# Prologue and first batch of a cross-attention and FFN kernel: other engines and another order for the preparatory work

## What was changed

The constant product bk Wq was four TensorE products with bk spread over columns; now VectorE sums the four chunks of Wq, each scaled by its bk column, and one TensorE product with a matrix of ones adds up the partitions, placed between G tiles 1 and 2 of the first batch. M is accumulated with all hi hi products of a chunk first, then lo hi, then hi lo (the last chunk goes tile by tile as before). The rows of the first norm are written by ScalarE (0, 1) and VectorE (2, 3); the transposed tiles get four banks and are converted in the order 0, 2, 1, 3. In the first batch the conversions of the context come later on ScalarE, the four dots with u come behind the last lo part of G on VectorE, and three lo parts of the FFN weights move from VectorE to GpSimd, where the order of the remaining work is changed as well. Three of twelve warming products go. Cut to its core:

```diff
-WARMING_PRODUCTS = 12
+WARMING_PRODUCTS = 9
...
+        ones, u_sums = spare[:, 2, P:2 * P], spare[:, 3, :]
...
-        bank_xnT = bank_s[:3] + bank_s[:1]
-        bank_t_in, bank_t_out, bank_bk = bank_s[1], bank_s[2], bank_s[3]
+        XNT_ORDER = (0, 2, 1, 3)
+        bank_xnT = bank_s
+        bank_t_in, bank_t_out, bank_bk = bank_s[2], bank_s[1], bank_s[3]
...
-            sp.dma_start(bk_col[:, :], bk_column).then_inc(bk_col_in, DMA)
             for c in range(NT):
                 load_wqk(c)
                 if c < 2:
                     load_x(0, 0, 2 * c)
                     load_x(0, 0, 2 * c + 1)
+            sp.dma_start(bk_col[:, :], bk_column).then_inc(bk_col_in, DMA)
...
-            sp.wait_ge(u_done, 1)
+            sp.wait_ge(u_summed, NT)
...
-            act.wait_ge(warmed, 1)
-            for j in range(NT):
-                norm_of_x(0, 0, j, first=True)
-            for c in range(NT):
+
+            act.wait_ge(offset_set, 1)
+            for j in range(2):
+                act.activation(row[:, j, :], x_sb[:, 0, j, :], ACT.Identity, bias=offset[:, j:j + 1],
+                               scale=rstd[:, j:j + 1]).then_inc(first_xn_set[0], 1)
+
+            def hi_of_m(c):
                 act.wait_ge(m_done, c + 1)
                 act.activation(m_hi[:, c, :], bank_m[c][:, :], ACT.Identity).then_inc(m_hi_set, 1)
-                act.wait_ge(first_xnT_done, c + 1)
-                act.activation(xnT_hi[:, :, tile(c)], spread(bank_xnT[c]), ACT.Identity).then_inc(xnT_hi_set, 1)
-
+
+            def first_hi_of_xn(n):
+                j = XNT_ORDER[n]
+                act.wait_ge(first_xnT_done, n + 1)
+                act.activation(xnT_hi[:, :, tile(j)], spread(bank_xnT[j]), ACT.Identity).then_inc(xnT_hi_set, 1)
+
+            hi_of_m(0)
+            first_hi_of_xn(0)
+            hi_of_m(1)
+            first_hi_of_xn(1)
+            first_hi_of_xn(2)
+            first_hi_of_xn(3)
+            hi_of_m(2)
+            hi_of_m(3)
...
-            act.wait_ge(ctx_in, DMA)
-            hi_of_ctx(0, 0)
-            hi_of_ctx(0, 1)
...
-                    hi_of_ctx(0, 2)
-                    hi_of_ctx(0, 3)
+                    act.wait_ge(ctx_in, DMA)
+                    hi_of_ctx(0, 0)
+                    hi_of_ctx(0, 1)
                     act.wait_ge(bq_products, NT + 1)
                     act.activation(bq_rows, bq_rows, ACT.Identity, accum_out=bqbk[:, :]).then_inc(g_bias_set, 1)
                     act.wait_ge(t_done, 2)
                     act.activation(t_out, bank_t_out[0:STACK, :], ACT.Identity).then_inc(t_hi_set, 1)
                 hi_of_g(1)
                 if first:
+                    hi_of_ctx(0, 2)
+                    hi_of_ctx(0, 3)
                     hi_of_wv(0)
...
+            def los_of_wf():
+                for n, (w, rows, columns) in enumerate(((W11, 0, 0), (W21, 1, 0), (W22, 1, 1))):
+                    pool.wait_ge(wf_hi_set, n + 1)
+                    pool.tensor_tensor(wf_lo[:, w, :, :], w_quarter(wfT_raw, rows, columns), full(wf_hi[:, w, :, :]),
+                                       ALU.subtract).then_inc(wf_lo_set, 1)
...
+                    los_of_wf()
                     pool.wait_ge(bias_in, 2 * DMA)
-                for j in range(NT):
-                    add_bv(b, slot, j)
-                if first:
+                    add_bv(b, slot, 0)
+                    add_bv(b, slot, 1)
                     los_of_wf_sums()
-                    for c in range(NT):
-                        lo_of_xn(b + 1, c)
+                    add_bv(b, slot, 2)
+                    add_bv(b, slot, 3)
+                    lo_of_xn(b + 1, 0)
+                    lo_of_xn(b + 1, 1)
+                    rstd_of_x1(b, 0)
+                    lo_of_xn(b + 1, 2)
+                    rstd_of_x1(b, 1)
+                    lo_of_xn(b + 1, 3)
+                    rstd_of_x1(b, 2)
                     q_dot_bk_of(b + 1, next_slot)
+                    rstd_of_x1(b, 3)
                 else:
+                    for j in range(NT):
+                        add_bv(b, slot, j)
...
-                for j in range(NT):
-                    rstd_of_x1(b, j)
+                if not first:
+                    for j in range(NT):
+                        rstd_of_x1(b, j)
...
-            dve.wait_ge(bk_col_in, DMA)
-            dve.wait_ge(ident_set, 2)
-            for c in range(NT):
-                dve.tensor_scalar(bk_wide[:, c, :], ident[:, :], 0.0, bk_col[:, c:c + 1], ALU.mult, ALU.add
-                                  ).then_inc(bk_spread, 1)
...
+            for j in range(2, NT):
+                dve.tensor_scalar(row[:, j, :], x_sb[:, 0, j, :], rstd[:, j:j + 1], offset[:, j:j + 1],
+                                  ALU.mult, ALU.add).then_inc(first_xn_set[1], 1)
...
+            lo_of_m(0)
+            first_lo_of_xn(0)
+            lo_of_m(1)
+            first_lo_of_xn(1)
+            first_lo_of_xn(2)
+            first_lo_of_xn(3)
+            lo_of_m(2)
+            lo_of_m(3)
+            for half in first_xn_set:
+                dve.wait_ge(half, 2)
+            dve.sem_inc(xn_set, NT)
+
+            def sum_of_u(e):
+                wq_rows, bk_rows_ = wq_raw[:, e, :], bk_col[:, e:e + 1]
+                if e == 0:
+                    dve.wait_ge(bk_col_in, DMA)
+                    dve.tensor_scalar(u_sums, wq_rows, bk_rows_, None, ALU.mult).then_inc(u_summed, 1)
+                else:
+                    dve.wait_ge(u_summed, e)
+                    dve.scalar_tensor_tensor(u_sums, wq_rows, bk_rows_, u_sums, ALU.mult, ALU.add
+                                             ).then_inc(u_summed, 1)
+
+            def rows_of_u():
+                dve.wait_ge(u_done, 1)
+
+                dve.wait_ge(t_done, 1)
+                dve.tensor_copy(u_rows[:, :], bank_bk[:, :]).then_inc(u_set, 1)
+                dve.tensor_reduce(sum_u[:, :], bank_bk[:, :], AX_X, ALU.add).then_inc(u_set, 1)
+                dve.wait_ge(u_set, 2)
...
+                    dve.wait_ge(wf_lo_set, 3)
...
-                    dve.wait_ge(u_set, 2)
-                    first_dot(0, 0)
-                    first_dot(0, 1)
+                    for e in range(NT):
+                        sum_of_u(e)
                     dve.wait_ge(g_bias_set, NT)
...
-                else:
-                    first_dot(0, 2)
                 lo_of_g(1)
                 if first:
+                    rows_of_u()
                     lo_of_t()
...
-                    first_dot(0, 3)
+                    lo_of_g(3)
+                    for j in range(NT):
+                        first_dot(0, j)
                     for j in range(NT):
                         stats_of_next(j)
                 means_of_next()
                 dot_of_next(1, spare[:, 1, :])
-                lo_of_g(3)
-                if first:
+                if not first:
+                    lo_of_g(3)
+                else:
                     wf_sums()
...
-                    lo_of_wf(W11, 0, 0, 1)
-                    lo_of_wf(W21, 1, 0, 2)
-                    lo_of_wf(W22, 1, 1, 3)
...
-            def bk_product(e):
-                last = pe.matmul(bank_bk[:, :], bk_wide[:, e, :], wq_raw[:, e, :],
-                                 start=(e == 0), stop=(e == NT - 1))
-                if e == NT - 1:
-                    last.then_inc(u_done, 1)
-
-            pe.wait_ge(bk_spread, NT)
             for e in range(NT):
-                if e < 2:
-                    pe.wait_ge(wqk_in[e], 2 * DMA)
-                    bk_product(e)
+                hi_hi, lo_hi, hi_lo = (wq_hi, wk_hi), (wq_lo, wk_hi), (wq_hi, wk_lo)
+
+                def m_step(c, left, right, first=False, last=False):
+                    return pe.matmul(bank_m[c][:, :], left[:, e, tile(c)], right[:, e, :], start=first, stop=last)
+
                 pe.wait_ge(wqk_hi_set, 2 * e + 2)
-                pe.wait_ge(wqk_lo_set[e], 2)
-                for c in range(NT):
-                    pe.matmul(bank_m[c][:, :], wq_hi[:, e, tile(c)], wk_hi[:, e, :], start=(e == 0), stop=False)
-                    pe.matmul(bank_m[c][:, :], wq_lo[:, e, tile(c)], wk_hi[:, e, :], start=False, stop=False)
-                    last = pe.matmul(bank_m[c][:, :], wq_hi[:, e, tile(c)], wk_lo[:, e, :],
-                                     start=False, stop=(e == NT - 1))
-                    if e == NT - 1:
-                        last.then_inc(m_done, 1)
+                if e < NT - 1:
+                    for c in range(NT):
+                        m_step(c, *hi_hi, first=(e == 0))
+                    pe.wait_ge(wqk_lo_set[e], 1)
+                    for c in range(NT):
+                        m_step(c, *lo_hi)
+                    pe.wait_ge(wqk_lo_set[e], 2)
+                    for c in range(NT):
+                        m_step(c, *hi_lo)
+                else:
+                    pe.wait_ge(wqk_lo_set[e], 2)
+                    for c in range(NT):
```

(58 more changed lines are left out.)

## The program it belongs to

```python
x = x + xattn(layernorm(x), ctx, ctx, Wq, bq, Wk, bk, Wv, bv)
x = x + ffn(layernorm(x), W, b, lora_down, lora_up, down_aux, up_aux)

def xattn(query, key, value, ...):
    q = query @ Wq.T + bq;  k = key @ Wk.T + bk;  v = value @ Wv.T + bv
    return softmax(q @ k.T) @ v

def ffn(h, ...):
    return h @ W.T + b + h @ (up_aux @ (lora_up @ (lora_down @ down_aux))).T
```

## Where the time went without the edit

| | before |
|---|---|
| time, median of 3 (lowest to highest) | 1760.91 us (1759.88 to 1762.75) |
| the profiled execution's own time | 1760.25 us |
| its span in the profile | 1758.4 us |
| PE busy | 1749.0 us, 99% |
| DVE, ACT, POOL busy | 79%, 45%, 67% |
| granted TensorE clock, mean | 0.998 of full speed |

### One profiled run, no edit

How to read it: one execution, slowest core, us unless ns; L and a number is a source line. 1 busy time by engine, 2 the same in 40 slices (tenths; PEclk the granted TensorE clock), 3 DMA queues, 4 the chain that set the end, 5 groups by cost and what they waited for, 6 DMA issues and landing times.

```text
span 1758.4 us, 28983 instructions
## 1 busy us (share of the span) xinstructions
PE 1749.0 (99%) x8944; PEld 1497.9 (85%) x8944; DVE 1389.9 (79%) x2742; ACT 795.0 (45%) x1410; POOL 1170.5 (67%) x1197
## 2 busy tenths in 40 slices
PE   9999999999999999999999999999999999999999
PEld 7788888888888888888888888888888888888888
DVE  6878877888878788778888787887787887878855
ACT  5545444445444454444454444444444544444432
POOL 3766776677666667766776766677667767666764
PEclk9999999999999999999999999999999999999999
DMA  7255455554445554555545555445555455554532
GB/s 247 51 128 104 111 123 125 129 116 98 122 123 124 128 99 113 123 125 128 116 97 125 123 124 137 96 108 123 124 125 120 94 125 124 123 135 96 111 82 73
DMA packets 843491, 206.56 MB, mean 117 GB/s; under 512 B 790862, under 2 KB 791118, under 8 KB 843364
## 3 DMA queue, kind: packets, MB, share of 16 engines
q1 hardware_dynamic: 843364, 204.94, 50.1%
HBM read 73.75 MB, written 33.55 MB: 61 GB/s over the span
## 4 chain that ended last, share of the span: by engine, by line
PE 97%; DVE 1%; ACT 0%; DMA 0%; issue 0%; SPq 0%; POOL 0%; DVEq 0%; POOLq 0%
PE bank_gv L1122 13%; PE bank_gv L1120 13%; PE bank_gv L1121 13%; PE bank_af L1120 7%; PE bank_af L1121 7%; PE bank_af L1122 7%; PE bank_s L1120 7%; PE bank_s L1122 7%; PE bank_s L1121 7%; PE bank_s L1140 6%; PE bank_s L1139 6%; PE bank_s L1137 6%; DVE wf_lo L759 0%; DMA x_sb<-in_wk 0%; PE bank_s L1127 0%; DVE row L781 0%
## 5 line engine op out<-in xcount | busy, mean ns | idle before, releaser
L631 POOL TENSOR_TENSOR xnT_lo<-xnT_lo,xnT_hi 128x512 fp32r<-128x512 f32 x124 | 156.9, 1299 | 167.6 <-DVE gT_lo L759 167.6
L452 ACT ACTIVATE row<-x_sb,offset,rstd 128x512 f32<-128x512 f32 x128 | 104.1, 813 | 264.4 <-POOL offset L652 264.3
L812 DVE TENSOR_TENSOR x_sb<-bank_s,x_sb 128x512 f32<-128x512 f32 x217 | 147.0, 689 | 96.1 <-PE bank_s L1140 94.8
L1120 PE MATMUL bank_af<-v_hi,gT_hi 128*128 128x512 f32 x512 | 201.3, 393 | 4.1 <-DVE v_lo L759 3.9
L1120 PE MATMUL bank_s<-ctx_hi,gT_hi 128*128 128x512 f32 x512 | 199.4, 389 | 1.5 <-DVE gT_lo L937 1.5
L1121 PE MATMUL bank_af<-v_lo,gT_hi 128*128 128x512 f32 x512 | 200.6, 392 | 0.0
L1122 PE MATMUL bank_af<-v_hi,gT_lo 128*128 128x512 f32 x512 | 200.2, 391 | 0.0
L1120 PE MATMUL bank_gv<-wv_hi,ctx_hi 128*128 128x512 f32 x512 | 199.5, 390 | 0.0
L1120 PE MATMUL bank_gv<-xnT_hi,m_hi 128*128 128x512 f32 x512 | 199.3, 389 | 0.0
L1122 PE MATMUL bank_s<-ctx_hi,gT_lo 128*128 128x512 f32 x512 | 199.2, 389 | 0.0
L1121 PE MATMUL bank_gv<-wv_lo,ctx_hi 128*128 128x512 f32 x512 | 199.2, 389 | 0.0
(11 more groups left out here) (172 smaller groups left out, 4696.0 us busy)
## 6 DMA issues: line engine op xcount, KB each, us to landing
x_sb<-in_x SPq DMA_DIRECT2D x128, 256.0 KB, 3.6
ctx_raw<-in_ctxT SPq DMA_DIRECT2D x32, 1024.0 KB, 5.5
out<-x_sb SPq DMA_DIRECT2D x127, 256.0 KB, 2.3
xnT_lo<-xn_blocks SPq DMA_DIRECT2D x496, 64.0 KB, 2.1
x1T_lo<-rows_blocks SPq DMA_DIRECT2D x496, 64.0 KB, 2.1
gT_lo<-rows_blocks SPq DMA_DIRECT2D x496, 64.0 KB, 2.1
x_sb<-in_wq SPq DMA_DIRECT2D x4, 256.0 KB, 4.6
x_sb<-in_wk SPq DMA_DIRECT2D x4, 256.0 KB, 5.2
```

The lines of the kernel that those rows point to most:

```text
L452: act.activation(row[:, j % 2, :], x_sb[:, slot, j, :], ACT.Identity, bias=offset1[:, j:j + 1], scale=rstd1[:, j:j + 1]).then_inc(xn1_set, 1)
L631: pool.tensor_tensor(xnT_lo[:, c, :], full(xnT_lo[:, c, :]), full(xnT_hi[:, c, :]), ALU.subtract).then_inc(xnT_lo_set, 1)
L812: dve.tensor_tensor(y, halves(bank_), y, ALU.add).then_inc(f_taken, 1)
L1120: pe.matmul(bank_[:, :], l_hi, r_hi, start=(c == 0), stop=False)
```

## A guess before measuring

TensorE was taken to bound the kernel. Gains of 2.5, 1.5, 3.9 and 2.8 us (together 10.7), less losses of 2.8, 1.3 and 0.9, left 5.7 us: 1755.2 us, range 1751.0 to 1758.5.

## On the chip

About level: a run takes 0.31% less time than it did.

The kernel with the change takes 1754.74 us (median of 9 runs, 1753.67 to 1756.86), the kernel before beside it 1760.54 us (1759.05 to 1762.75). The ratio is 0.9969, 95% interval [0.9959, 0.9978]: 5.8 us faster, 0.3%. The profiled execution took 1754.86 us, its span is 1753.0 us, and the granted clock is 1.00 over all of it (0.998 before).

A forecast was written before the change was run, and what follows sets the result against it.

The forecast's parts named there:

- the main term: TensorE's 3.88 us wait at 67.42 and the half clock behind it go, as wf_lo move to GpSimd: 3.9 and 2.8 us gained.
- clock and late inputs: Losses on TensorE: half clock behind the new wait, 1.3 us on average, and late v_lo and xnT_lo, about 0.9 us.
- The wait for v_lo inside the first output tile: TensorE's 3.88 us wait at 67.42 ends behind three wf_lo, which go to GpSimd: 3.9 us gained.
- the half clock behind it: After the wait at 67.42, fifteen TensorE products take 0.43 instead of 0.23 us; removing this gains 2.8 us.
- The first G tile 3.4 us earlier: Prologue: first product of G about 3.4 us earlier; a 0.9 us product of ones comes back, so 2.5 net.
- the 1.49 us wait for gT_lo gone: TensorE's wait at 42.94 goes because VectorE does that gT_lo ahead of the statistics: 1.5 us gained.
- A new wait of 2.8 us ahead of the third scores tile: First batch: TensorE there near 42.3, but the third wf sum frees its bank near 45.1: 2.8 us lost.
- The even chance that the new wait halves the clock: Behind the new wait at the third scores tile, half clock about evenly does or doesn't come: 1.3 us lost on average.
- Late v_lo and late xnT_lo: v_lo in the first output and xnT_lo of the next batch, behind more GpSimd work: about 0.9 us lost.

The follow-up runs named there:

- the repetition: The whole change run again beside the kernel before (1760.68 us) and GpSimd's part alone: 1754.06 us, ratio 0.9962 [0.9949, 0.9976].

## Review

### Why the prediction was right, and where it wasn't

The forecast was 1755.2 us, 5.7 us less, and 1754.74 was measured, 5.8 less. The side, the size and the main term (the lo parts of the FFN weights, the wf_lo, off VectorE) were right. Several of the steps were not, and they cancelled: ahead of the first output tile and in clock and late inputs the forecast booked 4.0 us of gain and 5.0 of loss, a net loss of 1.0. The pair of profiles shows 0.5 us gained there, then 0.9 lost between the second and the third batch and 1.3 in single waits later on, a net loss of 1.7. The main term was 0.4 us larger than forecast. That the total came within 0.1 us of the medians is in part luck.

The main cause, stated outright: the change is worth what its GpSimd part is worth. With only the three lo parts of the FFN weights moved from VectorE to GpSimd, and GpSimd's other work of the first batch in the new order, the kernel before took 1754.18 us beside 1754.06 for the whole change and 1760.68 for the kernel before, in the same rounds. With everything but the move of those lo parts it took 1760.50 us, no different from before (ratio 0.9998, interval 0.9989 to 1.0008).

- The wait for v_lo inside the first output tile and the half clock behind it, forecast at 3.9 and 2.8 us to be gained. Right: from the first output tile to the second batch TensorE took 17.95 us before and 10.88 after, 7.1 us less, with a granted clock of 1.00. The 2.8 was a little small: fifteen times 0.20 us is 3.0, and the trace of before has fourteen products in 6.17 us, which is 3.0 us over full speed.
- The first G tile 3.4 us earlier, of which 2.5 stay behind the product with ones, and the 1.49 us wait for gT_lo gone. Right for the first tile and the wait: 3.7 us, and no such wait. But 1.9 us stay (first V tile at 34.63 instead of 36.51), since TensorE also waits 0.66 us for VectorE's sum of Wq times bk, whose three accumulating steps took 5.28 us. Which part of the rebuilding gives the 3.7 us was not run apart.
- A new wait of 2.8 us ahead of the third scores tile, for the third wf sum (the sum that frees its bank). The place was right and the wait was 1.56 us, but 1.05 us more came 3 us later, for the first row of probabilities, 2.6 us together. This is the step that failed: the forecast treated the wait for a PSUM bank as a term to be subtracted, and let 1.2 us of the lead (4.0 less 2.8) pass. What sets the end of that whole stretch is VectorE's row of operations from the last gT_lo over dots, statistics and wf sums to the first maximum of the scores, with the small answers of GpSimd and ScalarE that it waits for. That maximum started at 46.42 us before and 46.35 after, and the lead of 3.7 us was 0.53 at the first output tile. With the four dots cut to 8 columns that row was 2.1 us shorter, and the two waits fell from 2.6 to 0.85 us. With the wf sums put ahead of the dots, where they fill no idle time of VectorE, the first maximum came at 49.98, and the one run took 1759.87 us although the bank was free.
- The even chance that the new wait halves the clock, 1.3 us on average. It cost nothing: the granted clock stayed at 1.00.
- Late v_lo and late xnT_lo, 0.9 us. These did not hold TensorE. Other small losses of about that size came instead: 0.26 us between G and V of the second batch, and 0.56 from there to its output, 0.41 of it a wait for which the profile shows no releaser.
- What the forecast did not see: the work that the move puts on GpSimd collides with the next thing GpSimd owes. With the lo parts moved alone, the kernel took 1757.92 us (1760.84 for the kernel before beside it); rstd of the first x1 tile (the rows behind attention) was taken up at 72.65 us, its variance having been ready from 67.02 on, TensorE waited 2.32 us in the second batch and then ran at half the granted clock, 4.2 us in all. The new order, rstd between the xnT_lo (the lo parts of the next batch), starts it at 69.11, and all of that is gone. The forecast booked the 6.7 us to the move and read the new order as mere cost; in fact 4.2 us of them hang on it.

So the prologue's rebuilding, the visible half of the change, brings 0.1 us in the time where it was measured against its absence, within what the runs of one kernel scatter in those rounds (up to 1.9 us), so that its 0.5 us at the first output tile can be neither confirmed nor excluded by the times. The gain of 6.66 us at the third batch is 5.4 at the end in this pair of profiles. It is not lost steadily: the lead keeps its value from batch to batch but for waits of 0.38 us (at 599.13) and 0.92 us (at 922.02) ahead of an output tile in the kernel after, and one of 0.25 us (at 605.67) in the kernel before. The profile shows no releaser for them, and their cause is open. One execution differs from the next by more (spans of 1751.9 to 1755.1 us in the nine runs after), and the medians say 5.8 and, in the repetition, 6.6.

### What to carry to other kernels

A lead on the busiest engine is worth something only as far as the next place where it meets another engine's unbroken row of work; compare when that row's next result is due before and after (here the first maximum, 46.42 and 46.35 us), not how early the lead begins. When work is moved off one engine, follow the receiving engine to the next small result that others wait for, and put that in between the large operations: here a first rstd 3.5 us earlier went with 4.2 us saved. Work that fills another wait is free, and moving it ahead to free a bank can cost: here 5 us in one run.

### What the runs showed of the hardware

VectorE operations with both inputs in SBUF took over twice as long beside a busy GpSimd. In the kernel before, one subtraction of 128x512 took 0.69 us while GpSimd was idle:

```profile
5.30 0.69 DVE L759 TENSOR_TENSOR gT_lo<-x_sb,gT_hi 128x512 fp32r<-128x512 f32 x1 [1.99 <-ACT gT_hi L418]
```

The same instruction for the three wf_lo, also with both inputs in SBUF and beside a busy GpSimd, took 1.71 us each (5.13 in all), and GpSimd did them in 1.27 us each after (3.81). In the kernel after, the accumulating steps of the Wq sum (three of them in 5.28 us, 1.76 each) ran beside GpSimd's products, while the same instruction on a PSUM input (two in 1.40 us, 0.70 each) was not slowed with GpSimd as busy:

```profile
21.85 5.28 DVE L896 SCALAR_TENSOR_TENSOR xn_blocks<-x_sb,bk_col,xn_blocks 128x512 f32<-128x512 f32 x3
27.05 1.40 DVE L994 SCALAR_TENSOR_TENSOR gT_lo<-bank_gv,g_bias,gT_hi 128x512 fp32r<-128x512 f32 x2
```

```profile
17.77 5.20 POOL L722 TENSOR_TENSOR rows_blocks<-rows_blocks,b_rows 128x512 f32<-128x512 f32 x4 [4.36 <-DMA rows_blocks<-in_wkT]
23.04 1.62 POOL L724 TENSOR_TENSOR b_rows<-b_rows,bv_rows 128x512 f32<-128x512 f32 x1
25.28 5.50 POOL L640 TENSOR_TENSOR ctx_lo<-ctx_raw,ctx_hi 128x512 fp32r<-128x512 f32 x4 [0.62 <-ACT ctx_hi L404]
```

The Trainium skill, page "SBUF — State Buffer", section "Who interferes with whom", says that a VectorE instruction with two SBUF inputs contends with a GpSimd instruction that reads SBUF; the VectorE rows above agree with it, 1.76 us against 0.70 for one PSUM input.

The granted clock was at half (1.2 instead of 2.4 GHz) behind waits of TensorE of 3.88, 3.89, 5.79 and 2.32 us, and stayed at 1.00 over one of 1.49 us and over the pair of 1.56 and 1.05 us with 3.0 us of work between them. After the 3.88 us wait fourteen products went at 0.44 us on average instead of 0.23. So here the wait of 1.49 us cost itself, and the one of 2.32 us, half again as long, cost 4.2 us.
